# Attention state on column tiles, queries on row tiles, and another order of the first chunk

### What does this kernel compute?

```python
# x: (8, 1024, 256) f32; 16 heads of 16; hidden width 768
xn = layernorm(x)
q, k, v = split_heads(xn @ Wq.T), split_heads(xn @ Wk.T), split_heads(xn @ Wv.T)
q, k = elu(q) + 1, elu(k) + 1
kv_state = einsum('bhnd,bhne->bhde', k, v)          # 16x16 for each head, over all 1024 tokens
k_state = k.sum(axis=2)
attn = einsum('bhnd,bhde->bhne', q, kv_state) / maximum(einsum('bhnd,bhd->bhn', q, k_state), 1e-6)
local = 3-tap convolution of xn along the tokens, a weight per channel, + conv_b
a = (attn + local) @ Wp.T + bp
f = (silu(xn @ wg.T) * (xn @ wu.T)) @ wd.T          # integer weights, scaled by 1/127
out = x + a + f
```

### What does the change do?

The state is summed for each chunk by itself, on four column tiles of 32 (each matmul takes 32 columns of k and 33 of v), VectorE copies the first chunk's sum and adds the second's to it. The queries run on two row tiles of 64, all of a chunk together, into four banks; the normalisation takes two tiles at a time for the maximum and the reciprocal and comes as a whole before `put_k(0)`. The order of work at the tail changes. In the first chunk the statistics, the x halves, the down scales, the down weights' high half and the second sum of x and bias stand at other places.

```diff
-D_SPLIT = 3
+D_SPLIT = 4
+FIRST_X_SPLIT = 3
...
-        QKV = [4, 5, 7, 4]
+        QKV = 4
...
@@ GpSimd @@
                     add_bias(b, 0)
-                    add_bias(b, 1)
...
                     put_xT(nb, ncx)
+                if isinstance(b, int) and b == 0 and c == 0:
+                    add_bias(b, 1)
...
@@ ScalarE @@
-                    if ahead and j == (X_SPLIT if attend else 1):
+                    if ahead and j == (X_SPLIT if attend else FIRST_X_SPLIT):
                         x_high(*((b, 1) if c == 0 else (b + 1, 0)))
...
@@ VectorE @@
+            def query_banks(bank):
+                return ps[:, bank:bank + 2 * R, 0:2 * KT * AW].rearrange("p (a r) (t n) -> p a r t n", r=R, n=AW)
+
+            def invert(b, c, p, bank):
+                dve.wait_ge(qkv_done, at(b, c, 2, p + 1))
...
+                nc.vector.tensor_scalar(den[:, p, :, :, :], query_banks(bank)[:, p, :, :, ROWS:AW], 1e-6, None,
+                                        ALU.max).then_inc(den_kept, 1)
+                dve.wait_ge(den_kept, at(b, c, 2, p + 1))
+                nc.vector.reciprocal(rden[:, p, :, :, :], den[:, p, :, :, :]).then_inc(den_inv, 1)
...
+                for i in range(2):
+                    ks = slice(i * KT, (i + 1) * KT)
+                    nc.vector.tensor_tensor(
+                        attn[:, 2 * p + i, :].rearrange("p (k r h e) -> p r k h e", k=KT, r=R, h=HPR),
+                        query_banks(bank)[:, p, :, ks, 0:ROWS].rearrange("p r k (h e) -> p r k h e", h=HPR),
+                        rden[:, p, :, ks, :].unsqueeze(4).broadcast_to([P, R, KT, HPR, HD]),
+                        ALU.mult).then_inc(attn_ready, 1)
...
                 def put_state():
                     dve.wait_ge(acc_done, at(b, c, 2, 2))
...
+                    acc = ps[:, STATE, 0:KT * VW].rearrange("p (k n) -> p k n", k=KT)
+                    if c == 0:
+                        nc.vector.tensor_copy(first_acc[:, :, :], acc).then_inc(acc_kept, 1)
+                        return
...
+                    nc.vector.tensor_tensor(whole_acc[:, :, :], first_acc[:, :, :], acc, ALU.add).then_inc(acc_kept, 1)
...
                 if attend:
                     normalise(b - 1, c, 0, QKV)
+                    normalise(b - 1, c, 1, QKV)
...
-                if attend:
-                    normalise(b - 1, c, 1, QKV)
...
+                if not past:
+                    stats(nb, ncx)
                 put_q()
                 if not past:
-                    stats(nb, ncx)
...
-                        if j == (X_SPLIT if attend else 1):
+                        if j == (X_SPLIT if attend else FIRST_X_SPLIT):
                             x_low(nb, ncx, 0)
                             x_low(nb, ncx, 1)
-                        if j == 1 and not past:
+                        if j == 2 and not past:
                             down_scales()
...
@@ VectorE, tail @@
                     hidden(5)
+                    normalise(b, 0, 0, LAST_QKV[0])
                     normalise(b, 0, 1, LAST_QKV[0])
...
                     put_y(b, 0, 1, LAST_YT[0])
+                    normalise(b, 1, 0, LAST_QKV[1])
+                    normalise(b, 1, 1, LAST_QKV[1])
                     y_low(b, 0, 0)
                     y_low(b, 0, 1)
-                    normalise(b, 1, 0, LAST_QKV[1])
-                    normalise(b, 1, 1, LAST_QKV[1])
...
@@ TensorE @@
+            def query(b, c, bank):
+                pe.wait_ge(state_ready, b + 1)
+                pe.wait_ge(q_ready, at(b, c, 1, 1))
+                for i in range(TILES):
+                    for k in range(KT):
+                        for r in range(R):
+                            rows = slice(r * ROWS, (r + 1) * ROWS)
+                            cols = slice((i % 2 * KT + k) * AW, (i % 2 * KT + k + 1) * AW)
+                            ins = nc.tensor.matmul(ps[:, bank + i // 2 * R + r, cols],
+                                                   q_sb[rows, c, k, i * P:(i + 1) * P], state[rows, k, :],
+                                                   start=True, stop=True, tile_position=(r * ROWS, 0))
...
@@ accumulate @@
                         for k in range(KT):
+                            for g in range(G):
+                                rows = slice(g * GROUP, (g + 1) * GROUP)
+                                ins = nc.tensor.matmul(ps[rows, STATE, k * VW:(k + 1) * VW],
+                                                       k_sb[:, i, k * P + g * GROUP:k * P + (g + 1) * GROUP],
+                                                       v_sb[:, i, k * G + g, :], start=(i == 0 and k == 0),
+                                                       stop=(i == TILES - 1), skip_group_check=True,
+                                                       tile_position=(0, g * GROUP))
...
                 if attend:
-                    pe.wait_ge(res_ready, at(b, c - 1, 2, 1))
-                    query(b - 1, c, 0, QKV)
-                    query(b - 1, c, 1, QKV)
+                    pe.wait_ge(res_ready, at(b, c - 1, 2, 2))
+                    pe.wait_ge(acc_kept, at(b, c, 1, 0))
+                    query(b - 1, c, QKV)
                 project_kv(1)
```

More of the change, by code:

```diff
@@ L46, in build @@
     CB = S // CHUNK
-    AW = P + HPB
-    VW = P + 1
+    GROUP = 32
+    G = P // GROUP
+    ROWS = 64
+    R = P // ROWS
+    HPR = ROWS // HD
+    AW = ROWS + HPR
+    VW = GROUP + 1
     assert CB == 2 and KT == 2 and TILES == 4 and KT * D == BANK and KT * PAIR == BANK
@@ L126, in build @@
         k_sb = sb("k_sb", [P, TILES, D])
-        v_sb = sb("v_sb", [P, TILES, KT, VW])
+        v_sb = sb("v_sb", [P, TILES, KT * G, VW])
         q_neg = sb("q_neg", [P, KT, CHUNK])
@@ L131, in build @@
         q_sb = sb("q_sb", [P, CB, KT, CHUNK])
+        row_mask = sb("row_mask", [P, ROWS])
+        first_acc = sb("first_acc", [P, KT, VW])
+        whole_acc = sb("whole_acc", [P, KT, VW])
         state = sb("state", [P, KT, AW])
-        den = sb("den", [P, TILES, KT, HPB])
-        rden = sb("rden", [P, TILES, KT, HPB])
+        den = sb("den", [P, 2, R, 2 * KT, HPR])
+        rden = sb("rden", [P, 2, R, 2 * KT, HPR])
         attn = sb("attn", [P, TILES, D])
@@ L155, in build @@
         WP = [4, 5]
-        DOWN = [gate_bank(J - 2), QKV[2]]
-        LAST_QKV = [[7, STATE, 4, 5], [2, 3, 0, 1]]
+        DOWN = [gate_bank(J - 2), 7]
+        LAST_QKV = [4, 0]
         LAST_YT = [[7, STATE], [2, 0]]
@@ L192, in build @@
         acc_done, state_ready = sem("acc_done"), sem("state_ready")
+        acc_kept, mask_made = sem("acc_kept"), sem("row_mask_made")
         q_done, q_parts, q_ready = sem("q_done"), sem("q_parts"), sem("q_ready")
@@ L333, in _ @@
             nc.gpsimd.memset(head_mask[:, :], 1.0).then_inc(consts, 1)
-            nc.gpsimd.memset(v_sb[:, :, :, P:VW], 1.0).then_inc(ones_made, 1)
+            nc.gpsimd.memset(v_sb[:, :, :, GROUP:VW], 1.0).then_inc(ones_made, 1)
             nc.gpsimd.memset(xT[:, 0, :, 0:1], 0.0).then_inc(ones_made, 1)
@@ L443, in key_parts @@
                     for i in range(2):
-                        ins = nc.scalar.activation(v_sb[:, 2 * p + i, :, 0:P],
-                                                   ps[:, bank + i, D:2 * D].rearrange("p (k n) -> p k n", k=KT),
+                        ins = nc.scalar.activation(v_sb[:, 2 * p + i, :, 0:GROUP],
+                                                   ps[:, bank + i, D:2 * D].rearrange("p (g n) -> p g n", n=GROUP),
                                                    ACT.Copy)
@@ L491, in step @@
                         high(p_w[0][:, :, :], w_raw["p"][:, :, :], "p", p_hi)
+                    if j >= 1:
+                        hidden_high(j - 1)
                     if j == D_SPLIT and not past:
                         high(d_w[0][:, :, :], ffn_raw["d"][:, :].rearrange("p (k n) -> p k n", k=J), "d", d_hi)
-                    if j >= 1:
-                        hidden_high(j - 1)
                     if attend and j == Y_SPLIT[0]:
@@ L626, in _ @@
             low(q_w[1][:, :, :], w_raw["q"][:, :, :], "q", q_w[0][:, :, :], q_hi, 1, q_lo)
+            dve.wait_ge(consts, 7)
+            nc.vector.tensor_reduce(row_mask[:, :], head_mask[:, :].rearrange("p (r n) -> p n r", r=R), AX.X,
+                                    ALU.add).then_inc(mask_made, 1)
             def gate_up_scales():
@@ L685, in attention_scales @@
                 nc.vector.tensor_scalar(cw[:, :, :], cw_raw[:, :, :], tap_up, None, ALU.mult).then_inc(taps_made, 1)
-            def normalise(b, c, p, banks):
+            def query_banks(bank):
+                return ps[:, bank:bank + 2 * R, 0:2 * KT * AW].rearrange("p (a r) (t n) -> p a r t n", r=R, n=AW)
+            def invert(b, c, p, bank):
+                dve.wait_ge(qkv_done, at(b, c, 2, p + 1))
+                if not (isinstance(b, int) and b == 0 and c == 0):
+                    dve.wait_ge(attn_ready, at(b, c, TILES, 2 * p - 2))
```

(69 more changed lines are left out.)

### Where does the old version spend its time?

How to read it: one execution, slowest core, us unless ns; L and a number is a source line. 1 busy time by engine, 2 the same in 40 slices (tenths; PEclk the granted TensorE clock), 3 DMA queues, 4 the chain that set the end, 5 groups by cost and what they waited for, 6 DMA issues and landing times.

```text
span 540.5 us, 9549 instructions
## 1 busy us (share of the span) xinstructions
PE 513.2 (95%) x3225; PEld 328.0 (61%) x3225; DVE 463.8 (86%) x931; ACT 333.2 (62%) x521; POOL 158.8 (29%) x146
## 2 busy tenths in 40 slices
PE   7957879999999999999999999999999999999996
PEld 7524536575665657566565656656575666657575
DVE  4987877889898888989898888988888898986796
ACT  1655664666666575576757566675756667575750
POOL 3162512215150421515051241506124150601040
PEclk9997998999999999999999999999999999999999
DMA  6604030040221304031120403022040402103012
GB/s 224 156 11 107 2 78 2 1 118 1 54 66 21 98 2 118 0 80 36 35 82 0 116 0 88 28 39 78 0 116 0 113 3 39 39 2 79 1 40 78
DMA packets 53818, 29.06 MB, mean 54 GB/s; under 512 B 34976, under 2 KB 53280, under 8 KB 53792
## 3 DMA queue, kind: packets, MB, share of 16 engines
q1 hardware_dynamic: 53248, 28.19, 19.4%
q10 hardware_dynamic: 544, 0.52, 0.3%
HBM read 11.93 MB, written 8.39 MB: 38 GB/s over the span
## 4 chain that ended last, share of the span: by engine, by line
PE 67%; DVE 18%; issue 8%; ACT 2%; POOL 2%; DMA 1%; SPq 0%; DVEq 0%; POOLq 0%
PE ps L1072 15%; PE ps L1053 14%; PE ps L1062 14%; PE ps L929 10%; PE ps L1008 6%; PE ps L1023 4%; DVE local L747 4%; DVE k_sb L763 3%; PE ps L964 2%; DVE bn_raw L524 2%; DVE attn L705 1%; DVE hid L798 1%; DVE res L814 1%; DVE rden L702 1%; POOL xn L291 1%
## 5 line engine op out<-in xcount | busy, mean ns | idle before, releaser
L467 ACT ACTIVATE act_g<-ps,scales 128x512 f32<-128x512 f32 x96 | 65.9, 687 | 63.0 <-PE ps L1062 62.6
L798 DVE SCALAR_TENSOR_TENSOR hid<-act_g,scales,ps 128x512 f32<-128x512 f32 x96 | 71.4, 745 | 31.1 <-ACT act_g L467 30.3
L747 DVE SCALAR_TENSOR_TENSOR local<-xT,cw,local 128x512 f32<-128x512 f32 x60 | 75.8, 1284 | 0.0
L804 DVE TENSOR_TENSOR hl<-hid,hh 128x512 f16<-128x512 f32 x96 | 68.5, 714 | 1.5
L327 POOL TENSOR_TENSOR xT<-xh,xl 128x1024 f32<-128x1024 f16 x16 | 34.0, 2126 | 114.8 <-DMA xl<-xn_l 104.6
L1053 PE MATMUL ps<-xh,g_wh 128*128 128x512 f16 x192 | 57.9, 383 | 8.6 <-DVE hid L798 8.6
L475 ACT ACTIVATE hh<-hid 128x512 f16<-128x512 f32 x96 | 59.7, 622 | 7.0 <-DVE hid L798 7.0
L1053 PE MATMUL ps<-xh,u_wh 128*128 128x512 f16 x192 | 57.6, 382 | 0.0
L1062 PE MATMUL ps<-xl,g_wh 128*128 128x512 f16 x192 | 57.6, 382 | 0.0
L1062 PE MATMUL ps<-xl,u_wh 128*128 128x512 f16 x192 | 57.5, 381 | 0.0
L291 POOL TENSOR_SCALAR xn<-x_in,neg_mean,rstd 128x256 f32<-128x256 f32 x64 | 54.8, 867 | 0.2
(11 more groups left out here) (129 smaller groups left out, 986.0 us busy)
## 6 DMA issues: line engine op xcount, KB each, us to landing
x_in<-in_L_attn_x_dram SPq DMA_DIRECT2D x16, 512.0 KB, 4.2
out_dram<-out_sb SPq DMA_DIRECT2D x16, 512.0 KB, 3.1
wg_int<-in_L_ffn_w_gate_dram SPq DMA_DIRECT2D x1, 768.0 KB, 7.1
wu_int<-in_L_ffn_w_up_dram SPq DMA_DIRECT2D x1, 768.0 KB, 8.6
wd_int<-in_L_ffn_w_down_dram SPq DMA_DIRECT2D x1, 768.0 KB, 5.5
wk_raw<-in_L_attn_Wk_dram ACTq DMA_DIRECT2D x1, 256.0 KB, 4.5
wv_raw<-in_L_attn_Wv_dram ACTq DMA_DIRECT2D x1, 256.0 KB, 5.7
wq_raw<-in_L_attn_Wq_dram SPq DMA_DIRECT2D x1, 256.0 KB, 5.3
```

Source lines behind the costliest of these rows:

```text
L467: nc.scalar.activation(act_g[:, j % 2, :], ps[:, gate_bank(j), :], ACT.Silu, scale=silu_in).then_inc(silu_ready, 1)
L747: nc.vector.scalar_tensor_tensor(out=here, in0=xT[:, c, k, side:side + CHUNK], scalar=cw[:, k, side:side + 1], in1=here, op0=ALU.mult, op1 ...
L798: nc.vector.scalar_tensor_tensor(out=hid[:, j % 2, :], in0=act_g[:, j % 2, :], scalar=h_mul, in1=ps[:, gate_bank(j) + 1, :], op0=ALU.mult, ...
L804: nc.vector.tensor_tensor(hl[:, j, :], hid[:, j % 2, :], hh[:, j, :], ALU.subtract).then_inc(hl_ready, 1)
```

### What were the times without the change?

| | before |
|---|---|
| median of 3 runs | 542.34 us (542.32 to 543.68) |
| profiled execution, its own time | 542.29 us |
| its span | 540.5 us |
| TensorE matmul (PE) busy | 513.2 us, 95% |
| VectorE (DVE) busy | 463.8 us, 86% |
| ScalarE (ACT) busy | 333.2 us, 62% |
| GpSimd (POOL) busy | 158.8 us, 29% |
| chain that ended last | PE 67%, DVE 18%, issue 8%, ACT 2%, POOL 2% |

### Did it help?

Change in run time: -2.8%.

The kernel took 528.0 us (median of 4 runs, 527.91 to 528.29) against 543.01 us before (median of 4): a ratio of 0.972, 95% interval 0.970 to 0.974. The change saves 15 us; 536.5 us was forecast, and 528.0 us lies under the range.

The account below looks back on a forecast made before the run. VectorE was taken to bound the stretch up to gate/up tile 2, TensorE the rest through the down projection. 542.3 - 1.5 (normalisation) - 5 (first chunk) + 0.8 (tail) = 536.6 us; stated 536.5 us, range 529 to 544 us.

Parts of the forecast that it names:

- What sets the pace between the end of the down projection and gate/up tile 2: In that stretch of a chunk, VectorE sets the pace and TensorE only just keeps step; afterwards TensorE is the bound.
- What VectorE saves there: VectorE's normalisation, 1.17 us, loses four small operations: 0.05 us off, twice in 14 chunks, 1.5 us saved.
- The state on column tiles: TensorE's accumulation after its wait for VectorE's second keys, now four column tiles: left at its 1.16 us, no gain.
- the strongest way to a slower kernel: Column tiles' weight loads don't hide: 0.8 us more for every second accumulation, 16 times, 12.8 us, giving 549 us.
- The queries on row tiles: TensorE's eight query records of 1.09 us might about halve, twice a chunk; absorbed in its wait for VectorE's second keys.
- The first chunk: Low halves of x move behind hidden tile 3, statistics ahead of the query sum; gate/up no longer held: 5 us saved.
- The tail: Second chunk's two normalisations, 1.17 us each, now precede the low halves of the first chunk's y: 0.8 us lost.

### Why was the prediction wrong?

The measured outcome, 15 us less, has three parts in the traces: 5.9 us ahead of the third chunk, 10.3 us in the 13 middle periods (31.23 to 30.44 us each), and 1.9 us lost in the last chunk and the tail. The main cause is in the middle periods: VectorE's new order no longer puts one of its long operations under the whole of a sum that GpSimd runs at the same time, and the shorter state sums keep TensorE from taking half of that gain back.

**What sets the pace between the end of the down projection and gate/up tile 2.** This gate/up tile is the third of six; it waits for the first hidden tile, VectorE's last work in that stretch. The prediction named VectorE, with TensorE just keeping step. That held. With GpSimd's sum of x and bias cut to a quarter in the kernel before, and nothing else touched, the kernel took 532.1 us (543.3 us uncut) and the period fell to 30.64 us, all of it TensorE's own path.

**What VectorE saves there: the step that failed.** The prediction counted instructions: four small ones go, the large ones stay, 0.05 us off each normalisation, 1.5 us in all (28 times 0.05 us is 1.4 us). In fact each normalisation got longer, from 1.17 to 1.35 us, and the middle periods gave 10.3 us. The saving lay in what the new order meets. GpSimd adds x and the bias at the same time in every middle chunk, 2.35 us when nothing holds it up, and a convolution tap (`local`) or key sum (`k_sb`) of VectorE, both with two operands in SBUF, stands still until that sum is over. Before, a tap stood there and took 2.85 us in place of 0.7 us. After, the normalisations, whose products read PSUM and aren't held (0.76 us a pair beside the sum), fill most of that time, and only a key sum is held, for 0.84 us. The page before showed it: the taps' mean was 1284 ns, where the residual and output operations of the same kind and shape, which read one operand from PSUM, took about 745 ns. The prediction took the taps as they stood, as work rather than as a wait. That this is the main cause of the middle chunks' gain, two runs show: with the second normalisation put back between the taps and all else as in the kernel after, the kernel took 539.4 us and its period was 31.24 us; with GpSimd's sum also cut to a quarter, 525.5 us and 30.45 us.

The Trainium skill, "SBUF — State Buffer", section "Who interferes with whom", says that a VectorE instruction with two SBUF inputs contends with a GpSimd instruction that reads SBUF, and that the port pair they share is an exclusive lock, so that the order of issue decides who waits. The traces agree: the held key sum ends 0.55 us behind GpSimd's 2.35 us operation, the products with one operand in PSUM keep their 0.76 us a pair, and before, GpSimd's sum took 2.75 us where a key sum had started ahead of it.

**The state on column tiles.** The prediction left an accumulation at its 1.16 us, as weight loads might eat the concurrency, and named 0.8 us more for every second one as the strongest way to a slower kernel. It fell from about 0.9 to 0.39 us. There are two in a chunk, both on TensorE's path, and they are the second term that was mis-sized: with whole-array sums put back the kernel took 534.5 us, 6.5 us more, and the period was 30.85 us. Without the shorter sums TensorE would have stopped the gain half-way. The two effects aren't independent: VectorE's new order with whole-array sums gives a period of 30.85 us, the short sums with VectorE's old order 31.24 us, and only both together 30.44 us. With the old order and the whole-array sums, and all else as in the kernel after, it took 548.2 us, more than the kernel before: the queries now write the state's bank too, so the first sum waits 0.86 us until the late normalisation has read them, and the longer sums come on top.

**The queries on row tiles.** The prediction let them fall to about half and counted nothing for it, as TensorE waits behind them anyway. They didn't fall: 1.94 us for a chunk in place of 2 x 0.93 us. In the kernel after, a fall would probably count, though no run tried it. There the chain runs from TensorE's q projection, behind the queries, through ScalarE's `q_neg` to VectorE, which now waits 0.33 us for it in this chunk. The Trainium skill, "TensorE: Matmul & The Clock Gate", section "Measured speedup vs the span model", gives 3.07 times for four row tiles of 32 and 512 columns. Two row tiles of 64 with 68 columns show no gain at all here, and this case's number decides. The two tiles do run side by side: their records start 7 ns apart. But the next pair starts only 112 ns after the one before, and the single records of 136 columns in the kernel before followed each other every 116 ns. A record of such a pair loads 128 columns of weights and takes 61 ns on average (1.94 us over 32); on column tiles, with 32 columns loaded, it takes 12 ns (0.39 us over 32). That the weight loads set both is an argument from these numbers and wasn't tried.

**The first chunk.** 5 us predicted, about 6 measured (5.9 us in the trace after; with that order alone, made to the kernel before, 6.1 us in its trace, and 536.2 us in place of 543.0 us). The step held: gate/up no longer waits for hidden tiles behind the low halves of x, and TensorE's longest wait for a hidden tile fell from 5.8 to 2.2 us.

**The tail.** 0.8 us back predicted, 1.9 us measured for the last chunk and the tail. The direction held: TensorE waits 2.1 us for the low halves of y there, behind the two normalisations.

The lower end of the range, 529 us, left 7.5 us for all that might go better than forecast. The middle chunks alone went 8.8 us better, and the measured time fell outside, 1 us under that end.

What isn't settled: the share of row tiles alone and the cause of the loss at the tail were read from the traces only, and no run has the column tiles in the kernel before.

### What carries over to other kernels?

Compare the mean time of every group with another group of the same operation and shape on the same engine. One that is far slower may be waiting within the instruction, and a new order can take that away without touching the work. Before weighing a new order on VectorE, lay GpSimd's timeline beside it, and put operations with an operand in PSUM where GpSimd is busy with a long SBUF operation. Where two engines' paths are within a few per cent of each other, size the gain as what the longer loses down to the second, and check whether new sharing of a bank has turned two paths into one.

### What did the runs show of the hardware?

A VectorE sum of two operands in SBUF that meets GpSimd's is held to the end of it, not slowed in proportion: a key sum took 2.87 us beside an operation of 2.35 us, 1.24 us beside one of 0.73 us, 1.52 us where only the last 0.97 us of it were left, against 0.68 us alone. Where the key sum started first it kept its 0.68 us, and GpSimd's sum took 2.75 us in place of 2.35 us. Products of one operand in PSUM and one in SBUF took 0.76 us a pair beside GpSimd's sum and away from it.

Four column tiles of 32 with 33 float32 columns summed 2.3 times faster than one matmul of 129 columns (0.39 against 0.90 us); two row tiles of 64 with 68 columns started 7 ns apart, but gained nothing over one matmul of 136 columns (1.94 against 1.86 us for a chunk's queries).
